# The last two blocks of a graph layer, written out in their own order on every engine

## The chip, the cores and the metric

The kernel runs on one core of a Trainium2 chip. The metric is the device time of one execution in microseconds (us). PE is TensorE, DVE is VectorE, ACT is ScalarE, POOL is GpSimd and SP is SyncE; each runs its own instructions in program order and meets the others through semaphores only.

## What is computed

The layer works on 2500 nodes of 256 features and 80,000 edges.

```
xn  = layernorm(x)
x   = x + gnn(xn) + mix(xn)          # gnn: mean over incoming edges @ W_l.T + xn @ W_r.T + b_r
                                     # mix: linear attention, LN, relu FF (256 -> 1024 -> 256), LN
w   = layernorm(x) @ wr + br         # one routing weight for each node
idx = top 1249 nodes by w
out = x + layernorm(x); at idx: + w * FFN(layernorm(x))   # gelu FFN, 256 -> 1024 -> 256
```

## The kernel before, in words

The nodes are 20 tiles (NT = 20) of 128 rows. After a first phase (norm, keys and values, sorting of the edges) one loop runs over the tiles with a pipeline of four stages: in step n the engines build the adjacency block of tile n (`one_hots` on DVE, `window` and the sum L1602/L1604 on PE), take tile n-1 (`t1`) through mean, attention and first norm, tile n-2 (`t2`) through the FF of 1024 hidden units (`to_hidden`, `relu`, `from_hidden`) and the second norm, and tile n-3 (`t3`) through the third norm and the routing weight. `steps` unrolls steps 0 to 4 and the last ones and loops over steps 5 to 18. Every engine has one function `mix` (POOL: `norm_tail`) that is run for steps 0 to 22; steps 20 to 22 only drain the pipeline, and there tile 19 (in the changed kernel `last`), 18 (`late`) and 17 (`third`) are finished. Nothing but the order in which `mix` names the stages and the semaphore waits sets the order of the work.

The routed FFN at the end takes its rows in five pairs of 128-row chunks. Chunks 0 to 5 come from tiles 0 to 15 alone (`FIRST` = 737 rows), so that their list can be found before the last tiles are done; this is lot 0. Lot 1 finds the rest once all 20 weights (`s["w"]`) are there. For each lot eight digits of a threshold are searched: DVE makes 16 counts for each partition (`count_over`, L1138 and L1143), PE adds them over the partitions (`count_over`, L1472), DVE reads the digit (`next_digit`, L1150). Then `masks` (L1163, L1164), on PE `ranks_within` and `ranks_across` with DVE's `totals` (L1168) between them, DVE's `slots` (from L1177), PE's `pick` (L1489), and `token_ids` (L1213 to L1216), which writes the list `sid` of row numbers. POOL then gathers the rows by `sid` (`gather_rows`, L552), PE turns them (`gathered`, L1638), ACT copies them (L777) and the FFN begins (`first_layer` L1650, `gelu` L784, `second_layer` L1661). The rounds of lot 0 are placed by hand at `if step == NT` and `if step == NT + 1` inside `mix`. Lot 1's rounds run under the FFN's first chunks.

On POOL four gathers stand in step 21, after tile 19's first norm and the third norm of tile 18, ahead of the second norm of tile 19 (`rs` L594). On ACT the third norms (L757) of all tiles stand ahead of `gathered(0)` (L777). On DVE `token_ids(0)` stands behind `norm3` of tile 18.

Of the kernel before, what the change touches and what calls it, by code (L numbers as in the profile page):

```python
# [4 lines left out]
P = 128  # L5
N = 2500
D = 256
DK = D // P
# [12 lines left out]
WG = 5  # L21
# [103 lines left out]
def gps_layer(nc, x, src, dst, w_l, w_r, w_q, w_k, w_v, w_o, w_1, w_2, f_1, f_2, rows, cols, out,  # L125
# [6 lines left out]
    with ctx:  # L132
# [16 lines left out]
        def sem(name):  # L149
# [179 lines left out]
            var rstd xn_ready x16 x16c xT xTc KV kvb kc kneg kexp kphi Q qb qneg qexp  # L329
            qphi acc kvm cov flag etr tot blkc oh win Aev agg num dnc rdx att atc aggr kvt kvtc mo moc T1 T1c OG  # L330
            og ogc ve1 r1 x1 gxb T2 T2c W1 rel W2 y1 ln2c ve2 r2 z1 x2 ve3 r3 ln3c
            xn2 wsum w base keys over cmp cnt_t digit mask tots totc pre slots ohb picked sids sidc wsc ybj T3 T3c F1 gel F2 yoc yo
            f_in w1_in ln1_in sh1 sh3 w1q w1t w1b w1n w1g w1h w1l w1r x1l xbg scop kcop rows2_in xnb x1b
# [20 lines left out]
        VSET = 16  # L354
# [97 lines left out]
        def _(pool):  # L452
# [108 lines left out]

            def norm_tail(st):
                t1, t2, t3 = st.back(1), st.back(2), st.back(3)
                if t3.real():

                    pool.wait_ge(s["ve3"], t3.done())
                    wait(pool, s["xn2"], t3.back(1).done())
                    G.tensor_tensor(shift[:, 2:3], mvs[:, 2, 0:1], minus_one[:, :], ALU.mult).then_inc(s["sh3"], 1)  # L568
                    G.tensor_tensor(rs[:, 2:3], ves[:, 2:3], minus_half[:, 0:1], ALU.pow).then_inc(s["sh3"], 1)
                    wait_apart(pool, s["sh3"], t3.done(2), (s["flag"], 1))  # L570
                    G.tensor_tensor(shift[:, 2:3], shift[:, 2:3], rs[:, 2:3], ALU.mult).then_inc(s["r3"], 1)
                    wait_apart(pool, s["xn2"], t3.done(), (s["flag"], 1))
                    G.tensor_tensor(xb[:, t3.par, D:2 * D], x2[:, :], xb[:, t3.par, 0:D], ALU.add).then_inc(s["base"], 1)  # L573
                if t1.real():

                    pool.wait_ge(s["ve1"], t1.done())
                    wait(pool, s["x1"], t1.back(1).done())
                    G.tensor_tensor(shift[:, 0:1], mvs[:, 0, 0:1], minus_one[:, :], ALU.mult).then_inc(s["sh1"], 1)  # L578
                    G.tensor_tensor(rs[:, 0:1], ves[:, 0:1], minus_half[:, 0:1], ALU.pow).then_inc(s["sh1"], 1)
                    wait_apart(pool, s["sh1"], t1.done(2), (s["flag"], 1))  # L580
                    G.tensor_tensor(shift[:, 0:1], shift[:, 0:1], rs[:, 0:1], ALU.mult).then_inc(s["r1"], 1)  # L581
                    pool.wait_ge(s["og"], t1.done())
                    wait(pool, s["x2"], t1.back(2).done())
                    G.tensor_tensor(gxb[:, t1.par, :], gx[:, :], cgb[:, :], ALU.add).then_inc(s["gxb"], 1)
                if st.j is None and st.n == NT + 1:
                    pool.wait_ge(s["sids"], 1)
                    pool.wait_ge(s["agg"], NT)
                    for u in range(2):
                        pool.wait_ge(s_bs[u], 16 * ET1 // 2)
                    gather_rows(0, 4)  # L590
                if t2.real():

                    pool.wait_ge(s["ve2"], t2.done())
                    G.tensor_tensor(rs[:, 1:2], ves[:, 1:2], minus_half[:, 0:1], ALU.pow).then_inc(s["r2"], 1)  # L594
                if t1.real():
                    pool.wait_ge(s["x1"], t1.done())
                    wait(pool, s["y1"], t1.back(1).done())
                    G.tensor_tensor(x1b[:, :], x1[:, t1.par, :], row["g1"], ALU.mult).then_inc(s["xbg"], 1)
                    wait_apart(pool, s["xbg"], t1.done(), (s["flag"], 1))
                    G.tensor_tensor(x1b[:, :], x1b[:, :], cb2[:, :], ALU.add).then_inc(s["x1b"], 1)  # L600
# [18 lines left out]
        def _(act):  # L619
# [7 lines left out]
            def qkv(st):  # L627
# [11 lines left out]
                if t.real():  # L639
# [7 lines left out]
                    A.activation(kneg[:, :], kb[:, :], ACT.Relu, scale=-1.0).then_inc(s["kneg"], 1)  # L647
# [4 lines left out]
                    A.activation(qneg[:, :], qb[:, :], ACT.Relu, scale=-1.0).then_inc(s["qneg"], 1)  # L652
                    act.wait_ge(s["kneg"], t.done())
                    wait(act, s["kphi"], t.back(1).done())
                    A.activation(kexp[:, :], kneg[:, :], ACT.Exp, scale=-1.0).then_inc(s["kexp"], 1)
                    act.wait_ge(s["qneg"], t.done())
# [54 lines left out]

            def mix(st):
# [12 lines left out]
                if a.real() and after_first(st):  # L725
                    adj_out(a, 0)
                    adj_out(a, 1)
                def relu(half):
                    act.wait_ge(s["W1"], t2.i * 2 + half + 1)
                    for m in range(half * HK // 2, (half + 1) * HK // 2):  # L730
                        i = A.activation(ht[:, m, :], pH[half][:, (m % 4) * P:(m % 4 + 1) * P], ACT.Relu,  # L731
                                         bias=b1c[:, m:m + 1], scale=w1rt[:, 1:2])
                    i.then_inc(s["rel"], 1)
                if t1.real():
                    act.wait_ge(s["dnc"], t1.done())
                    wait(act, s["T1"], t1.back(1).done())
                    A.activation(rd[:, :].rearrange("p (h f) -> p h f", h=HEADS),
                                 den[:, 1, :].unsqueeze(2).broadcast_to([P, HEADS, DH]), ACT.Copy).then_inc(s["rdx"], 1)
                if t2.real():
                    wait(act, s["W2"], t2.back(1).done())  # L740
                    relu(0)
                if t1.real():
                    act.wait_ge(s["T1"], t1.done())
                    wait(act, s["OG"], t1.back(1).done())
                    A.activation(at_t[:, :, :].rearrange("p k q -> p (k q)"), pX[:, 0:D], ACT.Copy).then_inc(s["T1c"], 1)
                if t2.real():
                    relu(1)
                if a.real() and after_first(st):
                    for w in range(2, 4):
                        adj_out(a, w)  # L750
                if t3.real():
                    act.wait_ge(s["r3"], t3.done())
                    wait(act, s["base"], t3.back(2).done())
                    if t3.j is not None or t3.n >= 2:
                        act.wait_ge(s_bs[t3.par], t3.half * 16)
                        act.wait_ge(s_os[t3.par], t3.half * 16)
                    A.activation(xb[:, t3.par, 0:D], x2[:, :], ACT.Identity, bias=shift[:, 2:3],  # L757
                                 scale=rs[:, 2:3]).then_inc(s["xn2"], 1)
                if a.real() and after_first(st):
                    for w in range(4, UPB):  # L760
                        adj_out(a, w)
                if t1.real():
                    act.wait_ge(s["r1"], t1.done())
# [990 lines left out]
```

## Time and profile before

| | us |
|---|---|
| median of 3 runs | 561.99 (561.83 to 562.16) |
| the profiled execution: own time | 560.37 |
| the profiled execution: span of the trace | 558.6 |
| PE busy | 508.6 (91%) |
| DVE busy | 428.5 (77%) |
| ACT busy | 254.8 (46%) |
| POOL busy | 218.0 (39%) |
| share of PE in the chain that ended last | 80% |

The times in the rows count from the start of the span. A line of a timeline has start, duration, engine, line of the kernel, operation, output and inputs; a bracket at its end says how long the engine sat idle before it and who released it. Matmul durations include the way through the array, so the distance from start to start is shorter than the duration.

### The profile page before, as it was taken

Reading aid. Unit: us, or ns where it says so; the run is one execution under the profiler, and the core shown is the slowest. Engines: PE = TensorE matmul, PEld = TensorE weight load, DVE = VectorE, ACT = ScalarE, POOL = GpSimd, SP = SyncE. Lnnn points to the kernel's source line nnn. Section 1 sums busy time; section 2 is a strip of 40 time slices with the busy share of each in tenths; the row PEclk is TensorE's granted clock in tenths of the full one; section 3 lists DMA queues with packets and bytes.
Section 4 is the critical chain, followed back from the end, with each engine's and each line's share of the span. In section 5 each row is a group of like instructions: output and inputs, shape, how many; then the busy total and the mean of one; then the engine's idle time right before and its main releaser. Section 6 shows DMA issues by size and latency. Waiting matters only on the chain.

```text
span 558.6 us, 13881 instructions
## 1 busy us (share of the span) xinstructions
PE 508.6 (91%) x4694; PEld 436.7 (78%) x4694; DVE 428.5 (77%) x1171; ACT 254.8 (46%) x702; POOL 218.0 (39%) x334
## 2 busy tenths in 40 slices
PE   1689899889999999999999999999999773999995
PEld 1357567568988999988999988999989662888884
DVE  4658999768899999899999999999898874374303
ACT  0337798535445555445555445555445322321230
POOL 5762632102445335444434444344453236003402
PEclk9979999899999999999999999999999987899999
DMA  8732422211411110011110111110120003101201
GB/s 261 252 119 79 149 77 76 68 39 36 146 58 58 60 58 23 33 56 56 56 53 13 46 56 56 56 37 27 49 71 31 29 0 114 52 1 46 79 6 38
DMA packets 30092, 36.61 MB, mean 66 GB/s; under 512 B 4008, under 2 KB 25333, under 8 KB 29930
## 3 DMA queue, kind: packets, MB, share of 16 engines
q1 hardware_dynamic: 26826, 29.90, 16.4%
q0 software_dynamic: 2128, 5.22, 3.0%
q10 hardware_dynamic: 1104, 1.06, 0.7%
q8 instruction: 19, 0.31, 0.2%
q14 instruction: 15, 0.12, 0.1%
HBM read 21.84 MB, written 14.32 MB: 65 GB/s over the span
## 4 chain that ended last, share of the span: by engine, by line
PE 80%; DVE 8%; DMA 4%; issue 3%; ACT 2%; POOL 2%; POOLq 0%; SPq 0%; DVEq 0%; ACTq 0%
PE bank L1508 12%; PE bank L1498 9%; PE bank L1602 8%; PE bank L1604 8%; PE bank L1463 8%; PE bank L1650 6%; PE bank L1661 5%; PE bank L1415 4%; PE bank L1567 3%; PE bank L1573 3%; PE bank L1576 3%; DMA f<-in_w 2%; PE bank L1423 2%; PE bank L1517 2%; DMA xn<-in_x 2%
## 5 line engine op out<-in xcount | busy, mean ns | idle before, releaser
L969 DVE TENSOR_TENSOR e<-iota_n,blk 128x1024 f16<-128x1024 f16 x320 | 184.2, 632 | 1.3 <-ACT blk L662 0.4
L1602 PE MATMUL bank<-xn,adj 128*128 128x257 f16 x400 | 92.6, 278 | 1.0 <-issue 0.9
L1604 PE MATMUL bank<-xn,adj 128*128 128x256 f16 x400 | 92.5, 277 | 0.0
L672 ACT ACTIVATE adj<-bank 128x320 f16<-128x320 f32 x152 | 58.5, 441 | 69.0 <-PE bank L1463 69.0
L1508 PE MATMUL bank<-w,hid 128*128 128x256 f32 x320 | 78.6, 389 | 0.0
L731 ACT ACTIVATE hid<-bank,colt,w1rt 128x128 f32<-128x128 f32 x160 | 59.9, 460 | 16.8 <-PE bank L1498 16.8
L1508 PEld LDWEIGHTS bank<-w,hid 128*128 128x128 f32 x320 | 57.9, 191 | 6.2
L1498 PE MATMUL bank<-x1t,w 128*128 128x128 f16 x960 | 58.4, 222 | 0.4 <-issue 0.4
L1463 PEld LDWEIGHTS bank<-e 128*128 128x128 f16 x1216 | 52.9, 99 | 6.5 <-issue 0.4
L1463 PE MATMUL bank<-e 128*128 128x80 f16 x1216 | 56.2, 202 | 0.3 <-ACT adj L672 0.3
L1498 PEld LDWEIGHTS bank<-x1t,w 128*128 128x128 f16 x960 | 55.5, 99 | 0.6 <-issue 0.5
L1604 PEld LDWEIGHTS bank<-xn,adj 128*128 128x128 f16 x400 | 39.6, 99 | 7.3
L1602 PEld LDWEIGHTS bank<-xn,adj 128*128 128x128 f16 x400 | 39.6, 99 | 7.3 <-issue 1.0
L1650 PE MATMUL bank<-e,f 128*128 128x256 f32 x160 | 39.9, 402 | 3.6 <-ACT e L777 3.6
L578 POOL TENSOR_TENSOR shift<-mvs,minus_one 128x1 f32<-128x1 f32 x20 | 11.6, 582 | 79.9 <-DVE ves L1054 79.9
L1415 PE MATMUL bank<-io,hid 128*128 128x512 f32 x80 | 41.5, 646 | 0.0
L568 POOL TENSOR_TENSOR shift<-mvs,minus_one 128x1 f32<-128x1 f32 x20 | 9.3, 467 | 81.3 <-DVE ves L1054 81.3
L1650 PEld LDWEIGHTS bank<-e,f 128*128 128x128 f32 x160 | 31.6, 202 | 8.4 <-ACT e L777 4.0
L784 ACT ACTIVATE e<-bank,colt 128x256 f32<-128x256 f32 x40 | 16.8, 470 | 41.2 <-PE bank L1650 41.2
L573 POOL TENSOR_TENSOR xb<-x,xb 128x256 f32<-128x256 f32 x20 | 21.7, 1086 | 30.0 <-ACT xb L757 30.0
L559 POOL DMA_INDIRECT out<-yo,sid x10 | 11.0, 1102 | 54.8 <-DVE yo L1309 53.3
L766 ACT ACTIVATE x<-r,shift,rs 128x256 f32<-128x256 f32 x20 | 12.0, 601 | 44.2 <-POOL shift L581 44.2
(237 smaller groups left out, 970.0 us busy)
## 6 DMA issues: line engine op xcount, KB each, us to landing
xq_d<-hid SPq DMA_DIRECT2D x40, 128.0 KB, 1.8
io<-xq_d SPq DMA_DIRECT2D x40, 128.0 KB, 2.1
xb_d<-xb SPq DMA_DIRECT2D x20, 256.0 KB, 2.0
io<-in_x SPq DMA_DIRECT2D x19, 128.0 KB, 2.1
out<-xb SPq DMA_DIRECT2D x19, 128.0 KB, 1.9
f<-in_f SPq DMA_DIRECT2D x2, 1024.0 KB, 7.0
xn<-in_x SPq DMA_DIRECT2D x3, 640.0 KB, 11.3
rowt<-in_rows SPq DMA_DIRECT2D x1, 1152.5 KB, 8.2
```

Source lines behind the costliest of these rows:

```text
L573: G.tensor_tensor(xb[:, t3.par, D:2 * D], x2[:, :], xb[:, t3.par, 0:D], ALU.add).then_inc(s["base"], 1)
L672: A.activation(adj[:, a.par, :, w * WPU * W:(w + 1) * WPU * W], pW[w % 2][:, 0:WPU * KEYS].rearrange("p (d c) -> p c d", c=NT), ACT.Copy). ...
L731: i = A.activation(ht[:, m, :], pH[half][:, (m % 4) * P:(m % 4 + 1) * P], ACT.Relu, bias=b1c[:, m:m + 1], scale=w1rt[:, 1:2])
L969: i = V.tensor_tensor(oh[:, w % OH, :, :].rearrange("p e (m r) -> p e m r", r=DUP), iota_n[:, 0:n].rearrange("p (m r) -> p m r", r=DUP).un ...
L1415: i = T.matmul(pKV[t.par][:, :], xt_s[:, t.par, k * P:(k + 1) * P], wkv[:, k, :], start=(k == 0), stop=(k == DK - 1))
L1463: i = T.matmul(pW[w % 2][:, v * KEYS:(v + 1) * KEYS], oh_s[:, w % OH, e, :], oh_k[:, w % OH, e, :], start=(j == 0), stop=(j == TPW - 1))
L1498: i = T.matmul(pH[m // 4][:, (m % 4) * P:(m % 4 + 1) * P], w_sb[:, wp, k, m * P:(m + 1) * P], xt[:, xp, k, :], start=(n == 0), stop=(n == ...
L1508: i = T.matmul(pY[:, 0:D], ht[:, m, :], w2[:, m, :], start=(m == 0), stop=(m == HK - 1))
L1602: T.matmul(pG[:, 0:D + 1], adj[:, a.par, c, :], xn16[:, c, D:2 * D + 1], start=(c == 0), stop=False)
L1604: i = T.matmul(pG[:, 0:D], adj[:, a.par, c, :], xn16[:, c, 0:D], start=False, stop=(c == NT - 1))
L1650: i = T.matmul(pF[g % 2][:, m % 2 * 2 * P:(m % 2 + 1) * 2 * P], f1[:, k, m * P:(m + 1) * P], x2t[:, q % 2, k, :], start=(k == 0), stop=(k ...
L1661: i = T.matmul(pR[u][:, 0:D], gt[:, q % 2, m, u * P:(u + 1) * P], f2[:, m, :], start=(m == 0), stop=(m == HK - 1))
```

## The change

The pipeline's function runs for 20 steps only. What steps 20 to 22 did is written out behind it, on each engine in an order of its own, for `last`, `late` and `third`. The stages' code becomes functions with the same operations. Beside that:

- PE: `mean_turned(last)` and `projections(last)` come ahead of the counts 3 and 4; count 5 comes behind both halves of `from_hidden(late)`; count 7 comes into the middle of `to_hidden(last)`; `ranks_across` between the halves of `from_hidden(last)`, `pick` behind them.
- DVE: `token_ids(0)` directly behind `slots(0)`, ahead of `after_ff(last)` and `norm3(late)`.
- POOL: two gathers, then `late`'s third norm and `last`'s second, then two gathers, `last`'s third norm, two gathers.
- ACT: the third norm of `last` goes behind the first `gelu`. One GELU of a single element in the idle time after `relu(last)` makes the table load come there.
- Semaphores: the ones for waits of an engine on itself are merged (`own`, `neg`, `sh1`, and `ln2c` and `ln3c` with 3 instead of 2 counts for each tile). The number of waits is the same.

```diff
             def norm2(t):
-                V.scalar_tensor_tensor(out=z1[:, :], in0=r2[:, :], scalar=mvs[:, 1, 0:1], in1=row["g2"], op0=ALU.subtract,
-                                       op1=ALU.mult).then_inc(s["z1"], 1)
-                dve.wait_ge(s["z1"], t.done())
+                lk = Chain(dve, s["ln2c"], 3, t.i)
+                lk.n = 2
+                lk(V.scalar_tensor_tensor(out=z1[:, :], in0=r2[:, :], scalar=mvs[:, 1, 0:1], in1=row["g2"],
+                                          op0=ALU.subtract, op1=ALU.mult))
...
 # POOL
-            steps(pool, NT + 3, norm_tail)
+            steps(pool, NT, norm_tail)
+            shift1(last)
+            shift3(third)
+            base(third)
+            root2(late)
+            scaled(last)
+            pool.wait_ge(s["sids"], 1)
+            pool.wait_ge(s["agg"], NT)
+            for u in range(2):
+                pool.wait_ge(s_bs[u], 16 * ET1 // 2)
+            gather_rows(0, 2)
+            shift3(late)
+            base(late)
+            root2(last)
+            gather_rows(2, 4)
+            shift3(last)
+            base(last)
             gather_rows(4, SURE)
...
 # ACT
-            steps(act, NT + 3, mix)
+            steps(act, NT, mix)
+            spread(last)
+            act.wait_ge(s["W2"], NT - 2)
+            relu(late, 0)
+            mean_out(last)
+            relu(late, 1)
+            first_norm(last)
+            third_norm(third)
+            act.wait_ge(s["W2"], NT - 1)
+            relu(last, 0)
+            relu(last, 1)
+            act.wait_ge(s["T1c"], NT)
+            A.activation(at_t[0:P, 0, 0:1], ones[:, 0:1], ACT.Gelu_apprx_tanh)
+            third_norm(late)
...
                     gelu(q, d)
+                    if q == 0 and d == 0:
+                        third_norm(last)
...
 # DVE
-            steps(dve, NT + 3, mix)
+            steps(dve, NT, mix)
+            next_digit(0, 1)
+            count_over(0, 2)
+            heads_and_mean(last)
+            next_digit(0, 2)
+            count_over(0, 3)
+            queries(last)
+            next_digit(0, 3)
+            count_over(0, 4)
+            after_attention(last)
+            next_digit(0, 4)
+            count_over(0, 5)
+            stats3(third)
+            next_digit(0, 5)
+            count_over(0, 6)
+            low_of_turned(last)
+            next_digit(0, 6)
+            count_over(0, 7)
+            after_ff(late)
+            next_digit(0, 7)
+            masks(0)
+            norm3(third)
+            norm2(late)
+            totals(0)
+            stats3(late)
+            slots(0)
+            token_ids(0)
+            after_ff(last)
+            norm3(late)
+            norm2(last)
+            stats3(last)
+            norm3(last)
...
 # PE
-            steps(pe, NT + 2, mix)
+            steps(pe, NT, mix)
+            to_hidden(late, 2)
+            mean_turned(last)
+            count_over(0, 3)
+            projections(last)
+            count_over(0, 4)
+            pe.wait_ge(s["y1"], NT - 2)
+            from_hidden(late, 0)
+            from_hidden(late, 1)
+            count_over(0, 5)
+            turned(last)
+            count_over(0, 6)
+            to_hidden(last, 7)
+            ranks_within(0)
+            pe.wait_ge(s["y1"], NT - 1)
+            from_hidden(last, 0)
+            ranks_across(0)
+            from_hidden(last, 1)
+            pick(0)
```

The functions named there hold what `mix` and `norm_tail` held. The two of PE that are moved furthest:

```diff
+            def mean_turned(t1):
+                pe.wait_ge(s["aggr"], t1.done())
+                wait(pe, s["x1l"], t1.back(1).done())
+                if not after_first(t1):
+                    pe.wait_ge(s["scop"], WG)
+                pe.wait_ge(s["rdx"], t1.done())
+                for k in range(DK):
+                    T.transpose(pG[:, k * P:(k + 1) * P], rd[:, k * P:(k + 1) * P], ident[:, :])
+                for k in range(DK):
+                    i = T.transpose(pX[:, k * P:(k + 1) * P], at_in[:, k, :], ident[:, :])
+                i.then_inc(s["T1"], 1)
+
+            def projections(t1):
+                pe.wait_ge(s_xt[t1.par], (t1.half + 1) * 16)
+                for k in range(DK):
+                    T.matmul(pN[:, D:2 * D], xts[:, t1.par, k * P:(k + 1) * P], wrr[:, k, :], start=(k == 0),
+                             stop=False)
+                pe.wait_ge(s["T1c"], t1.done())
+                for k in range(DK):
+                    T.matmul(pN[:, D:2 * D], at_t[:, k, :], wl[:, k, :], start=False, stop=(k == DK - 1))
+                pe.wait_ge(s["att"], t1.done())
+                for k in range(DK):
+                    i = T.matmul(pN[:, 0:D], qn[:, k, :], wo[:, k, :], start=(k == 0), stop=(k == DK - 1))
+                i.then_inc(s["OG"], 1)
```

## Rows read from the trace of the kernel before

**Rows 1.** Busy time by stretch: us, PE, PEld, DVE, ACT, POOL, PEclk, DMA share, GB/s.

```profile
301.00:318.00 17.00, 16.95 (x195) 15.30 (x192) 15.55 (x41) 8.76 (x24) 7.78 (x11) 1.00 0.14 46
435.25:473.05 37.80, 22.07 (x186) 18.89 (x185) 24.58 (x94) 9.67 (x25) 13.33 (x24) 0.89 0.16 50
...
473.05:478.10 5.05, 5.05 (x12) 4.07 (x13) 3.69 (x13) 2.09 (x3) 2.54 (x3) 0.50 0.52 165
...
473.05:545.00 71.95, 71.05 (x346) 60.30 (x346) 27.25 (x93) 20.18 (x45) 13.75 (x13) 0.96 0.12 38
```

**Rows 2.** Timeline of ACT at the FFN's start: start, us, engine, line.

```profile
471.92 0.60 ACT L757 ACTIVATE xb<-x,shift,rs 128x256 f32<-128x256 f32 x1 [10.31 <-POOL shift L571]
472.43 0.58 ACT L777 ACTIVATE e<-bank 128x512 f32<-128x512 f32 x1
473.02 1.28 ACT L784 ACT_TABLE_LOAD   x1
```

**Rows 3.** Timeline of POOL: the second gather of pair 0.

```profile
464.84 0.95 POOL L552 DMA_INDIRECT xn<-xb_d,sid  x1 [0.30 <-issue]
```

**Rows 4.** Timeline of PE around the FFN's start.

```profile
458.97 0.55 PE L1489 MATMUL bank<-adj 128*128 128x12 f16 x16
...
468.40 1.09 PE L1638 MATMUL bank<-ident,xn 128*128 128x128 f32 x4 [5.25 <-DMA xn<-xb_d,sid]
473.05 7.99 PE L1650 MATMUL bank<-e,f 128*128 128x256 f32 x24 [3.57 <-ACT e L777]
```

**Rows 5.** Timeline of DVE: slots(0) begins; token_ids(0) begins.

```profile
455.07 0.16 DVE L1177 TENSOR_SCALAR need<-bank 128x1 f32<-128x1 f32 x1 [0.74 <-PE bank L1483]
...
462.60 0.16 DVE L1213 COPY stok<-bank 128x12 f32<-128x12 f32 x1
```

**Rows 6.** Timeline of DVE from the last adjacency sum to totals(0).

```profile
436.87 0.16 DVE L1033 TENSOR_SCALAR den<-bank 128x8 f32<-128x8 f32 x1
...
437.92 0.42 DVE L1052 BATCH_NORM_STATS2 bn<-x 128x6 f32<-128x256 f32 x1
...
438.72 0.17 DVE L1150 SCALAR_TENSOR_TENSOR dig_j<-bank,grid 128x16 f32<-128x16 f32 x1
...
445.00 0.41 DVE L1107 CUSTOM_DVE_ANT_0 yb<-xb,rowt 128x256 f32<-128x256 f32 x1
...
445.57 0.43 DVE L1062 TENSOR_TENSOR r<-bank,xn 128x256 f32<-128x256 f32 x1
...
447.05 0.16 DVE L1150 SCALAR_TENSOR_TENSOR dig_j<-bank,grid 128x16 f32<-128x16 f32 x1
...
448.87 0.17 DVE L1150 SCALAR_TENSOR_TENSOR dig_j<-bank,grid 128x16 f32<-128x16 f32 x1 [0.49 <-PE bank L1472]
...
450.69 0.42 DVE L1081 TENSOR_TENSOR r<-bank,x1b 128x256 f32<-128x256 f32 x1 [0.47 <-PE bank L1508]
...
452.32 0.23 DVE L1164 TENSOR_SCALAR mk<-low_key,top 128x16 f32<-128x16 f32 x1
...
452.98 0.83 DVE L1095 SCALAR_TENSOR_TENSOR x<-z,rs,gxb 128x256 f32<-128x256 f32 x1
...
454.06 0.27 DVE L1168 COPY totb<-bank 40x128 f32<-40x128 f32 x1
```

**Rows 7.** Timeline of PE in the same stretch.

```profile
437.32 1.50 PE L1498 MATMUL bank<-x1t,w 128*128 128x128 f16 x24
...
448.44 0.40 PE L1472 MATMUL bank<-sums,ones 128*128 128x16 f32 x2 [1.03 <-DVE sums L1143]
448.68 1.97 PE L1508 MATMUL bank<-w,hid 128*128 128x256 f32 x8
...
454.39 0.65 PE L1483 MATMUL bank<-tri,totb 40*128 40x41 f32 x2 [1.20 <-DVE totb L1168]
```

**Rows 8.** Timeline of ACT in the same stretch.

```profile
441.31 1.50 ACT L731 ACTIVATE hid<-bank,colt,w1rt 128x128 f32<-128x128 f32 x4
...
448.51 0.60 ACT L766 ACTIVATE x<-r,shift,rs 128x256 f32<-128x256 f32 x1 [5.22 <-POOL shift L581]
```

More of the change, by code:

```diff
@@ L585, in norm_tail @@
[L585 to L590, printed above, removed]
+                    shift3(t3)
+                    base(t3)
+                if t1.real():
+                    shift1(t1)
                 if t2.real():
-                    pool.wait_ge(s["ve2"], t2.done())
-                    G.tensor_tensor(rs[:, 1:2], ves[:, 1:2], minus_half[:, 0:1], ALU.pow).then_inc(s["r2"], 1)
+                    root2(t2)
@@ L595, in norm_tail @@
                 if t1.real():
[L596 to L600, printed above, removed]
-            pool.wait_ge(s["const"], NCONST)
-            steps(pool, NT + 3, norm_tail)
+                    scaled(t1)
@@ new lines, in _ @@
+            pool.wait_ge(s["const"], NCONST)
+            steps(pool, NT, norm_tail)
+            last, late, third = Tile(NT - 1), Tile(NT - 2), Tile(NT - 3)
+            shift1(last)
[9 more added lines that the diff above has]
+            shift3(late)
@@ L724, in mix @@
                     act.wait_ge(s["kcop"], WG)
-                if a.real() and after_first(st):
+                if after_first(st):
                     adj_out(a, 0)
                     adj_out(a, 1)
[L728 to L733, printed above, removed]
@@ L734, in mix @@
                 if t1.real():
[L735 to L738, printed above, removed]
+                    spread(t1)
                 if t2.real():
                     wait(act, s["W2"], t2.back(1).done())
-                    relu(0)
+                    relu(t2, 0)
@@ L742, in mix @@
                 if t1.real():
-                    act.wait_ge(s["T1"], t1.done())
-                    wait(act, s["OG"], t1.back(1).done())
-                    A.activation(at_t[:, :, :].rearrange("p k q -> p (k q)"), pX[:, 0:D], ACT.Copy).then_inc(s["T1c"], 1)
+                    mean_out(t1)
                 if t2.real():
[L747 to L750, printed above, removed]
+                    relu(t2, 1)
@@ L751, in mix @@
+                if after_first(st):
+                    adj_out(a, 2)
+                    adj_out(a, 3)
                 if t3.real():
[L752 to L758, printed above, removed]
@@ L1173, in slots @@
                 nb = (SURE, REST)[lot]
-                lk = Chain(dve, s["slots"], 9, lot)
+                lk = own
                 dve.wait_ge(s["pre"], lot + 1)
@@ L1625, in _ @@
-            steps(pe, NT + 2, mix)
+                pe.wait_ge(s["Aev"], a.i * UPB + UPB)
+                wait(pe, s["att"], a.back(1).done())
+                for c in range(NT):
+                    T.matmul(pG[:, 0:D + 1], adj[:, a.par, c, :], xn16[:, c, D:2 * D + 1], start=(c == 0),
+                             stop=False)
+                    i = T.matmul(pG[:, 0:D], adj[:, a.par, c, :], xn16[:, c, 0:D], start=False, stop=(c == NT - 1))
+                    if t1.real() and c == NT // 2 - 1:
+                        turned(t1)
+                    if step == NT - 1 and c == NT // 2 - 1:
+                        count_over(0, 0)
@@ new lines, in mix @@
+                i.then_inc(s["agg"], 1)
+                if not after_first(a):
+                    pe.wait_ge(s["kvm"], 1)
+                    heads(a)
+                    for k in range(DK):
+                        i = T.transpose(bank[0][:, k * P:(k + 1) * P], kvm[:, k, :], ident[:, :])
+                    i.then_inc(s["kvt"], 1)
+                    for g in range(1, WG):
+                        if g == WG - 1:
+                            pe.wait_ge(s["kvtc"], 1)
+                            for k in range(DK):
+                                i = T.matmul(bank[1][:, k * D:(k + 1) * D], kvt[:, k, :], wo[:, k, :], start=True, stop=True)
+                            i.then_inc(s["mo"], 1)
+                        transpose_edges(g)
```

297 lines of the change are left out of this document (121 added, 176 removed).

## The prediction

> **What bounds the kernel now.** I first cut the span into stretches [rows 1]. In the steady loop PE is busy 16.95 of 17.00 us, DVE 15.55: PE is the bound, and DVE has 1.45 us to spare. The change touches no operation there. In the FFN, from 473.05 on, PE is busy 71.05 of 71.95 us: whatever comes there later follows from when it begins. Between the two, from the last adjacency sum at 435.25 to the first FFN matmul at 473.05, PE has 22.07 us of work in 37.80. That stretch is latency, and it is the one that is rewritten. So the question is when the FFN begins, and I read backwards from there along the chain.
>
> The FFN's first matmul waited for ACT [rows 4]. ACT had copied the turned rows from 472.43, and ahead of that copy in its queue stood the third norm of the last tile, for which it had sat idle 10.31 us [rows 2]. The rows themselves were turned from 468.40 to 469.49, released by the gather's landing [rows 4]. The gather that this waited for was issued at 464.84 [rows 3]. The list of row numbers was read by DVE from 462.60 on, but `pick` had it ready at 458.97 + 0.55 = 459.52 [rows 4, 5]: three us went on the third norm of tile 18 in front. And `slots` began at 455.07 [rows 5]. So there are three places to gain: before `slots`, between `pick` and the reading, and in ACT's queue.
>
> **First part: until slots begins.** Up to 436.87 nothing differs. The building stones are distances between starts [rows 6, 7]: mean of the tile 437.92 - 436.87 = 1.05; `stats3` 0.80 (437.92 to 438.72); `norm3` 0.57 (445.00 to 445.57); `after_attention` 1.48 (445.57 to 447.05); a digit and its count 1.39 until PE's sum (447.05 to 448.44), 0.43 more until DVE can read the next digit (448.87), of which DVE itself is held about 1.3; `after_ff` with digit 7 and both masks 1.86 (450.69 to 452.32 + 0.23). On PE eight f32 matmuls of 256 columns occupy some 1.75 (1.97 with the last one's way out), 24 of `to_hidden` 1.4, the four transposes half of the 1.09 that they take at the lower clock [rows 4, 7].
>
> - DVE reads digit 2 at 436.87 + 1.05 = 437.9 (before: 438.72, behind `stats3`), and count 3 reaches PE at 439.3. PE's second half of `to_hidden(late)` ends at 437.32 + 1.4 = 438.7, the transposes at 439.2, count 3 follows at once, then 12 matmuls of the projections, 2.65, until 442.2; their result is out at 442.35. Before, DVE took it at 445.57, so tile 19 is 3.2 us ahead. ACT's copy of the mean and DVE's `queries` come at 439.3 to 439.8 and lie under the matmuls with wrr; what is late next is count 4, ready at 441.6 and held on PE until 442.15. `after_attention` hides that.
> - DVE: `after_attention` 442.35 to 443.85, digit 4, its count sums out at 445.2. On PE count 5 stands behind both halves of `from_hidden(late)`, 3.5 us from 442.4 on: 445.9. Digit 5 at 446.3 (before 447.05); `stats3(third)` lies in this wait.
> - Digit 6: 446.3 + 1.82 = 448.1 (before 448.87). `turned(last)` on PE at 446.1 needs ACT's x1: before, 448.51 + 0.60 came 2.06 after DVE's statistics ended [rows 6, 8], here 443.85 + 2.06 = 445.9. That is covered by 0.2 only; any more goes one to one into digits 6 and 7. `low_of_turned` fits under count 6.
> - PE starts `to_hidden(last)` at 448.1; count 7 is there at 449.5, as the first 24 matmuls end. DVE goes on with `after_ff(late)` at 449.4 and has the masks at 449.4 + 1.86 = 451.25 (before 452.55). PE ends `to_hidden(last)` at 451.1, so `ranks_within` has no delay: 451.3 to 451.8. `from_hidden(last, 0)` until 453.6, and `ranks_across` only then; it took 0.68 from its start until DVE went on (454.39 to 455.07 [rows 5, 7]), part of it at the lower clock; half of that gives 453.95.
> - DVE meanwhile: `norm3` 0.57, `norm2` 1.3 (0.66 until its second operation, 452.32 to 452.98, and 0.83 at most for that [rows 6]), `totals` 0.3, `stats3(late)` 0.80: from 451.15 to 454.1. ACT's relus of tile 19 (1.50 for four [rows 8]) end at 451.1 and 452.7, ahead of their matmuls by 0.7 and 1.2.
>
> `slots` begins at 454.1 instead of 455.07: **-0.97**. Of 3.2 us won on tile 19 so little is left since the eight rounds on DVE and PE stay one chain. Bounds: nothing gained, if one of the close covers fails, 0; 453.95 if PE alone decided, -1.12.
>
> The 0.83 of norm2's last operation stood beside POOL's scaling of x1, and it will again. The Trainium skill (GPSIMD Engine Reference, Specifications) says that the two engines share their SBUF interfaces, with contention where DVE reads two SBUF inputs; the row agrees, as an operation of three SBUF inputs took 0.83. By the rule DVE is free at 454.1; without it at 453.75, and PE's 453.95 would set the start: 0.15 us apart.
>
> **Second part: reading the list.** From the start of `slots` to `pick` it is 458.97 - 455.07 = 3.90, the same operations. `pick` took 0.55. Then DVE waits for nothing: `token_ids` at 454.1 + 3.9 + 0.55 + 0.05 = 458.6, before 462.60: 4.0 earlier, of which 0.97 was counted: **-3.03**. POOL has `scaled(last)` behind it by about 453 (it waits for tile 18's `after_ff` at 449.8 and its root). From `token_ids` to the issue of the second gather 464.84 - 462.60 = 2.24, to its landing 468.40 - 464.84 = 3.56 more. Both are the same: 458.6 + 5.8 = 464.4. That four gathers become two changes nothing for the first pair: it was issued first before too. What it gives is that POOL is free 2.5 us sooner for the third norm of `late`, for which DVE and ACT now wait behind the list; ACT is done with it at about 463.6, ahead of the copy.
>
> **Third part: ACT's queue.** Before, 473.05 - 469.49 = 3.56 from turned rows to the FFN. Now the copy runs at once: 0.62 (472.43 to 473.05) and a few hundredths: **-2.90**. The late norm of the last tile has to come between the first two GELUs; eight matmuls at the lower clock are 2 x 1.75 = 3.5 us, the next eight (7.99 - 3.5) / 2 = 2.25 [rows 4], a pair of GELUs some 0.8 (an estimate from the relus' 1.50 for as many columns, less two starts), and the norm takes 0.60: 1.4 us of room for it. POOL gets to the second pair of gathers at about 465.2 and, at 0.95 + 0.30 each [rows 3], to the last tile's third norm at 467.7; with some 1.1 us for its three small operations the norm can run from 468.8 on, and runs at 466.15 + 3.5 + 0.8 = 470.5. Its weight on DVE follows at 471.7, and lot 1's first count some 3.6 later (two row products, the keys, a count of 1.39), at 475.3. PE asks for that after 24 matmuls, 4 transposes and 16 more, 12 us into the FFN, at 478.1: covered by 2.8. The second pair of gathers has landed by 471.3 and is wanted after 24 matmuls, at 474.1.
>
> **Costed at nothing.** The GELU table's 1.28 [rows 2] ran under the first FFN matmuls already, as the load ended at 474.30 and the first eight matmuls had ended at 476.6. Early or late is worth 0; only without that cover would it be 1.28. The extra GELU of one element lies in ACT's idle time. The merged semaphores leave every wait in place. At the half-rate start, PEclk is 0.50 (1.2 GHz) from 473.05 to 478.10 [rows 1], after a PE that had been idle but for four transposes; this costs half of 5.05, 2.5 us. PE will again have had little to do, so I leave it; bounds: none of it (2.5 more gained), and one as long again (2.5 less).
>
> **Sum.** 0.97 + 3.03 + 2.90 = 6.9 us. The profiled execution, 560.37 for a span of 558.6, would be 553.5. The median of the runs is 1.6 above it, and I take the same difference: 561.99 - 6.9 = 555.1.
>
> **The rivals.**
> - *The forecast*, gain 5.4 to 8.4 us, 553.6 to 556.6: 0.70.
> - *PE's clock falls while the search runs.* `to_hidden(last)` and `from_hidden(last, 0)` twice as slow: +1.4, +1.4, +1.75 and 0.3 ahead of `slots`, less about 0.4 (DVE comes to digit 7 and to `slots` a little after PE), some 4.4 later: gain 2.5, 559.6. For it: PE is not full there. Against it: before, PE had gaps of 1.03 and 1.20 us in front of rows of this stretch [rows 7], more than there are now, and the mean granted clock from 435.25 to 473.05 was 0.89 even so [rows 1]. 0.12.
> - *The GELU set lacks Identity.* Before, only a copy and GELUs ran behind the load, so no row shows it. Then the norm between the GELUs brings two loads of 1.28 plus itself, 3.2 against 1.4 of room: 1.8 lost, 556.9. 0.03. The Trainium skill (ScalarE: Activation LUTs, Table sets: the hidden batching unit) says that cheap functions such as relu, copy and identity are in every set, against this rival. It puts a switch at 2.66 with a drain; by that the loss would be 4.5 and the time 559.6. No run here shows it yet.
> - *More than forecast*, the half-rate start shorter by most of its length: gain above 8.4, below 553.6: 0.06.
> - *It does not bring the start forward*: the search's chain or a later wait for lot 1's counts takes it back. Break-even for the latter is 2.5 + 6.9 = 9.4 us of lateness. 562: 0.04.
> - *Slower*, by one mechanism: the merged semaphores have other multiples of the tile number, and inside the loop each such wait on DVE may need one more register instruction. The place is the 20 blocks. It shows only beyond DVE's 1.45 us of room, and outweighs the gain from 0.35 us more per block: 1.8 us for two waits. At 2.0 us: 20 x 0.55 - 6.9 = +4.1, 566. Against it: the count of waits and their operations is the same. 0.05.
>
> **How the numbers follow.** What can be told from no change is 0.2%, 1.1 us. Faster: 0.70 + 0.12 + 0.03 + 0.06 = 0.91; same 0.04; slower 0.05. The range 553.0 to 558.6 holds the forecast, the table rival, half of the larger gains and a third of the clock's: 0.80.
>
> **What would show it.** `slots` starting near 454.1, `token_ids` within 0.1 us of `pick`, the second gather near 460.8, turned rows near 464.4, the first FFN matmul near 466.1; ACT's table load at about 453; one load of the GELU set only; the loop's period unchanged. I am wrong if x1 of the last tile comes after 446.1 by much, if PEclk leaves 1.00 between 448 and 456, or if the first pair of gathers lands later than 3.6 us after its issue.

## The result and the profile after

The changed kernel took 551.98 us (median of 4 runs, 551.08 to 553.02), the kernel before, beside it, 562.08 (561.83 to 563.64): a ratio of 0.9835 with a 95% interval of 0.9802 to 0.9868. The forecast was 555.1 with a range of 553.0 to 558.6, so the time lies 1.0 below the range. The profiled execution took 551.08 for a span of 549.3, against 560.37 for 558.6 before. A second set of 6 runs of the changed kernel, in the experiments below, had a median of 553.92.

The first view cuts both spans alike: 9 us of the first phase, then 327.80 us from the first adjacency matmul on (to 0.08 ahead of the last one), from the last `den` to the FFN's first matmul, and the FFN (columns as in [rows 1]). The kernel before:

```profile
33.00:42.00 9.00, 7.32 (x37) 5.35 (x38) 4.73 (x15) 2.88 (x10) 5.10 (x22) 0.81 0.23 74
107.10:434.90 327.80, 324.48 (x3613) 292.98 (x3614) 292.48 (x760) 162.86 (x433) 136.81 (x200) 0.99 0.16 51
436.87:473.05 36.18, 20.85 (x168) 17.74 (x165) 23.03 (x89) 9.67 (x25) 13.33 (x24) 0.88 0.17 52
473.05:558.60 85.55, 78.23 (x378) 66.30 (x378) 31.71 (x106) 20.18 (x45) 17.66 (x17) 0.96 0.12 38
```

The changed kernel, in the same view:

```profile
33.00:42.00 9.00, 7.81 (x58) 6.64 (x57) 5.95 (x17) 4.82 (x17) 5.90 (x24) 1.00 0.22 74
104.50:432.30 327.80, 324.42 (x3613) 292.94 (x3614) 292.63 (x761) 162.86 (x433) 137.17 (x200) 0.99 0.16 51
434.26:463.90 29.64, 19.54 (x168) 16.31 (x166) 22.65 (x84) 10.86 (x25) 10.83 (x19) 0.91 0.12 40
463.90:549.30 85.40, 77.99 (x378) 66.07 (x378) 32.56 (x111) 19.42 (x45) 20.09 (x22) 0.96 0.15 46
```

From the first to the last adjacency matmul it is 327.89 before (107.09 to 434.98) and 327.83 after (104.55 to 432.38), and the FFN lasts 85.40 instead of 85.55. The rewritten stretch went from 36.18 to 29.64: **-6.54**, where the prediction had -6.9. But everything in it also starts 2.61 earlier (434.26 instead of 436.87). The first adjacency matmul already starts at 104.5 instead of 107.1 (2.54 earlier), in code that the change hardly touches, and the first row of each table shows where to look: PE's granted clock is 0.81 there in the one and 1.00 in the other.

The rewritten stretch by DVE's timeline of the changed kernel (start, us): the last `den`, the digits 2, 4, 5 and 6, the second mask, the start of `slots` and the reading of the list.

```profile
434.26 0.15 DVE L1087 TENSOR_SCALAR den<-bank 128x8 f32<-128x8 f32 x1
...
435.31 0.16 DVE L1206 SCALAR_TENSOR_TENSOR dig_j<-bank,grid 128x16 f32<-128x16 f32 x1
...
441.31 0.16 DVE L1206 SCALAR_TENSOR_TENSOR dig_j<-bank,grid 128x16 f32<-128x16 f32 x1
...
443.64 0.17 DVE L1206 SCALAR_TENSOR_TENSOR dig_j<-bank,grid 128x16 f32<-128x16 f32 x1 [0.17 <-PE bank L1530]
...
445.48 0.18 DVE L1206 SCALAR_TENSOR_TENSOR dig_j<-bank,grid 128x16 f32<-128x16 f32 x1 [0.16 <-PE bank L1530]
...
448.53 0.23 DVE L1219 TENSOR_SCALAR mk<-low_key,top 128x16 f32<-128x16 f32 x1
...
450.12 0.83 DVE L1150 SCALAR_TENSOR_TENSOR x<-z,rs,gxb 128x256 f32<-128x256 f32 x1
...
451.87 0.15 DVE L1232 TENSOR_SCALAR need<-bank 128x1 f32<-128x1 f32 x1
...
456.37 0.17 DVE L1268 COPY stok<-bank 128x12 f32<-128x12 f32 x1 [0.64 <-PE bank L1547]
```

Its PE: the last search product ahead of `slots`, `pick`, the turned rows, the FFN.

```profile
451.20 0.41 PE L1541 MATMUL bank<-tri,totb 40*128 40x41 f32 x2
...
455.70 0.56 PE L1547 MATMUL bank<-adj 128*128 128x12 f16 x16 [2.17 <-DVE adj L1256]
462.13 1.09 PE L1705 MATMUL bank<-ident,xn 128*128 128x128 f32 x4 [5.86 <-DMA xn<-xb_d,sid]
463.90 4.63 PE L1717 MATMUL bank<-e,f 128*128 128x256 f32 x10 [0.69 <-ACT e L831]
```

And its ACT: the table load now lies in an idle stretch, and the copy of the turned rows runs as soon as they are out.

```profile
450.36 1.28 ACT L826 ACT_TABLE_LOAD   x1
451.65 0.20 ACT L826 ACTIVATE at_t<-ones 128x1 f32<-128x1 f32 x1
460.69 0.60 ACT L762 ACTIVATE xb<-x,shift,rs 128x256 f32<-128x256 f32 x1 [8.84 <-POOL shift L569]
463.25 0.60 ACT L831 ACTIVATE e<-bank 128x512 f32<-128x512 f32 x1 [1.96 <-PE bank L1705]
467.72 0.84 ACT L838 ACTIVATE e<-bank,colt 128x256 f32<-128x256 f32 x2 [3.87 <-PE bank L1717]
468.44 0.60 ACT L762 ACTIVATE xb<-x,shift,rs 128x256 f32<-128x256 f32 x1
```

The three terms, as distances within each profile: from `den` to `slots` 17.61 instead of 18.20, -0.59 (forecast -0.97); from `slots` to the reading 4.50 instead of 7.53, -3.03 (forecast -3.03); from the reading to the turned rows 5.76 instead of 5.80; from these to the FFN 1.77 instead of 4.65, -2.88 (forecast -2.90). Together -6.54. The distance from the reading to the turned rows holds the gathers' landing; it lies between 5.75 and 6.06 over all profiles, so a difference of 0.3 there is scatter.

### The profile page after: what moved, and what is told of

The parts are those of the page before. It is cut to its first block, busy times and chain, and to the rows that moved or that the text cites. A ratio compares the mean times of both kernels' runs of the same rounds, so it can differ in the third digit from the quotient of the medians.

```text
span 549.3 us, 13890 instructions
## 1 busy us (share of the span) xinstructions
PE 505.5 (92%) x4694; PEld 433.8 (79%) x4694; DVE 429.0 (78%) x1171; ACT 255.3 (46%) x703; POOL 219.6 (40%) x334
## 4 chain that ended last, share of the span: by engine, by line
PE 81%; DVE 6%; DMA 4%; issue 4%; ACT 2%; POOL 1%; POOLq 0%; SPq 0%; DVEq 0%; ACTq 0%
PE bank L1569 12%; PE bank L1559 9%; PE bank L1648 8%; PE bank L1650 8%; PE bank L1521 8%; PE bank L1717 7%; PE bank L1728 5%; PE bank L1473 4%; PE bank L1605 3%; PE bank L1612 3%; PE bank L1609 3%; DMA f<-in_w 2%; PE bank L1481 2%; PE bank L1578 2%; DMA xn<-in_x 2%
## 5 line engine op out<-in xcount | busy, mean ns | idle before, releaser
L1559 PE MATMUL bank<-x1t,w 128*128 128x128 f16 x960 | 57.2, 219 | 0.4 <-issue 0.4
L1559 PEld LDWEIGHTS bank<-x1t,w 128*128 128x128 f16 x960 | 54.3, 98 | 0.5 <-issue 0.5
L536 POOL TENSOR_TENSOR xn<-xn,rowt 128x256 f32<-128x256 f32 x20 | 19.7, 995 | 28.7 <-DVE xn L998 28.6
```

The source lines that it names most:

```text
L1559: i = T.matmul(pH[m // 4][:, (m % 4) * P:(m % 4 + 1) * P], w1[:, wp, k, m * P:(m + 1) * P], x1t[:, xp, k, :], start=(n == 0), stop=(n == l ...
```

## The experiments

Each kernel ran beside the kernel before. There are four sets, each on one chip with its own runs of the kernel before: e1 to e4; e0, e5, e7 and e8; e6, e9 and e10; e11. A ratio is always to the kernel before of the same set.

**Do the merged semaphores shorten the first phase?** The one edit that reaches it was put into the kernel before, alone:

```
- A.activation(kneg[:, :], ...).then_inc(s["kneg"], 1)
+ A.activation(kneg[:, :], ...).then_inc(s["neg"], 1)
- A.activation(qneg[:, :], ...).then_inc(s["qneg"], 1)
- act.wait_ge(s["kneg"], t.done())
+ A.activation(qneg[:, :], ...).then_inc(s["neg"], 1)
+ act.wait_ge(s["neg"], t.i * 2 + 1)
- act.wait_ge(s["qneg"], t.done())
+ act.wait_ge(s["neg"], t.i * 2 + 2)
- V.tensor_reduce(out=w1tot[:, 0:1], ...).then_inc(s["w1t"], 1)
- dve.wait_ge(s["w1t"], 1)
+ link(V.tensor_reduce(out=w1tot[:, 0:1], ...))
```

> The kernel before, with nothing of the last blocks changed: only the merged waits of the first phase are taken over (kneg and qneg counted in one semaphore, the reduction of w1tot linked). Theory 'clock': the 2.56 us that the changed kernel won between 33 and 42 us of its span are an extra half-rate stretch of PE and a later landing of a weight load in the one execution profiled, with no cause in the code; this kernel then has the time of the kernel before, within 0.2%, and its first adjacency matmul begins anywhere between 104.5 and 107.1. Theory 'waits': the merged semaphores shorten the first phase; this kernel is then 2.5 us faster than before and begins that matmul near 104.5.

561.60 us, ratio 1.0008 (0.9985 to 1.0030): no gain, and at most some 1 us either way. Its first adjacency matmul was at 107.2. The reverse, the changed kernel with these semaphores apart again:

> The changed kernel with the first phase's semaphores apart again, as before; all else as changed. Theory 'clock': same time as the changed kernel, some 10 us under before (whatever made up the first phase's part stays spread over executions). Theory 'waits': 2.5 us slower than the changed kernel, some 7 us under before, with the first adjacency matmul near 107.1. Theory 'layout' (the shorter code in the last blocks shifts something of the first phase, such as a load): 10 us under before and that matmul near 104.5.

553.28 us, ratio 0.9873 (0.983 to 0.9916), 7.7 under before, with the first adjacency matmul at 107.3 and 29.8 from `den` to the FFN: taken alone, the figures that theory 'waits' expected. But e1 speaks against that theory, and so do the next two. The kernel before once more, with no edit:

> The kernel before once more, unchanged, for a second profile of it. Theory 'clock': its first adjacency matmul need not begin at 107.1 again; times come in steps of some 1.7 us, one for each half-rate stretch of PE in the first phase. Theories 'waits' and 'layout': it begins at 107.1 again within 0.3.

559.90 us (557.46 to 562.93), ratio 0.9996 (0.9975 to 1.0018). The profiled execution had its first adjacency matmul at 104.2, with 36.2 us from `den` to the FFN: so the kernel before also has the short first phase at times. The changed kernel, run again in another set, had the long one:

> The changed kernel once more, for more executions of it. So far unchanged copies of the kernel before ran from 557.5 to 562.9, and the stretch ahead of the first adjacency matmul took 107.2 or 104.4 us whatever the code. Theory 'clock': the changed kernel spreads as widely, its median over more runs is 6.5 us under before (554.5 beside 561), and 552.0 was a sample with mostly short first phases. Theory 'all real': its median stays 10 us under before, 552 or less.

553.92 us (552.51 to 556.42), ratio 0.9890 (0.9852 to 0.9929); the first adjacency matmul at 107.9, and 29.8 from `den` to the FFN. The two swap places. PE's timeline of the first phase, this execution of the changed kernel:

```profile
36.14 1.95 PE L1428 MATMUL bank<-ln1c,f 128*128 128x1 f32 x16 [1.68 <-DVE w1sq L923]
37.95 0.41 PE L1465 MATMUL bank<-ident,xn 128*128 128x128 f32 x2
38.20 3.03 PE L1473 MATMUL bank<-io,hid 128*128 128x512 f32 x4
```

The same of e3, the kernel before:

```profile
34.15 1.95 PE L1370 MATMUL bank<-ln1c,f 128*128 128x1 f32 x16 [1.04 <-DVE w1sq L867]
35.96 0.41 PE L1407 MATMUL bank<-ident,xn 128*128 128x128 f32 x2
36.21 1.88 PE L1415 MATMUL bank<-io,hid 128*128 128x512 f32 x4
```

PE stands before the 16 small products of `offset_of_hidden` until DVE has summed the squares of the FF's first weights (`w1sq`). After a wait of 1.68 the next four products of 512 columns took 3.03 instead of 1.88: the half-rate clock. Over the eleven profiles with this order, PE's clock from 33 to 42 us was 1.00 in four (first adjacency matmul at 104.2, 104.5, 104.8, 106.3) and 0.66 to 0.82 in seven (107.1 to 108.7), kernels before and changed in both sets. The wait alone doesn't sort them: 1.27 stood in one of the seven, 1.60 in one of the four. Nor does the tail: of the three with the old one, one had the short phase, of the eight with the new one, three.

**Take the wait away.** The offset products one step later, in the changed kernel:

```
- if st.n == 7:
+ if st.n == 8:
...
- if st.n in (5, 6):
+ if st.n in (6, 7):
...
-     offset_of_hidden((st.n - 5) * 4 + m)
+     offset_of_hidden((st.n - 6) * 4 + m)
```

> The changed kernel with the 32 small matmuls of the offsets of the hidden bias (L1428 there) one step later in the first phase, so that PE does not stand still for them: it waited 1.7 us for DVE's squares in the profiles whose first phase took 107.2 and 1.0 to 1.3 in those with 104.5. Theory 'the wait lets the clock fall': the second half-rate stretch is gone in every execution, the first adjacency matmul begins at 103 to 104.5, and the spread of the times shrinks by 2.5 us. Theory 'chance': both lengths still occur.

549.82 us, ratio 0.9822 (0.9785 to 0.9859), 4.1 below e0 of the same set. The narrower spread that was expected did not come: 547.04 to 552.19, against 552.51 to 556.42 in e0. In PE's timeline the products follow with no wait, and the next ones run at full rate:

```profile
35.96 0.61 PE L1489 MATMUL bank<-oh 128*128 128x129 f32 x4
36.41 1.84 PE L1428 MATMUL bank<-ln1c,f 128*128 128x1 f32 x16
38.11 0.41 PE L1465 MATMUL bank<-ident,xn 128*128 128x128 f32 x2
38.36 1.88 PE L1473 MATMUL bank<-io,hid 128*128 128x512 f32 x4
```

The first adjacency matmul is at 101.8, earlier than the 103 to 104.5 expected. From it to the last one it is 326.64 instead of 327.83, but that is not the edit: with it e10 has 328.40 and e11 328.26, and e1 without it 326.58. In e1 and e8 the second tile's adjacency matmuls begin 18.8 after the first's, in the other twelve profiles 19.9 to 20.5. This is a second place where executions differ. The same three lines in the kernel before, with nothing of the change:

> This is the kernel before with nothing of the change, and only the sixteen-matmul offset reductions of the first phase one step later. First-phase theory (the spread of 2.5 to 3 us in the time of every kernel arises where PE waits for these reductions, and has nothing to do with the rewritten tail): no wait before the sixteen reductions near 36 us; the first adjacency matmul begins near 102 instead of 104.2 to 107.9; one half-rate stretch less; the time falls by about 4, as it did for the changed kernel (553.92 to 549.82): ratio 0.993, near 557; from the last den to the FFN's first matmul still 36.2 us. Rival (the earlier first phase came from an execution drawn well, or it is worth something only with the new tail): ratio 0.997 to 1.000, first adjacency matmul at 104 to 107.

556.07 us (554.06 to 557.57), ratio 0.9916 (0.9888 to 0.9944): 4.1 below the 560.19 beside it. First adjacency matmul at 102.0, 36.2 from `den` to the FFN. So moving the products is worth 4 us whichever tail the kernel has. Not all of this is the clock: against the four profiles that kept 1.00 (105.0 in the mean) the three with the edit (101.8, 102.0 and 102.3) are still 2.9 ahead. There the wait before the products is gone, and PE's wait near 60 us for the one-hot columns (`oh`) fell from 1.72 to 0.18, while the one behind it, for `flag`, rose from 0.52 to 1.47.

**Where does the second term come from?** The list read behind `norm3(late)` again, and POOL's third norm of `late` ahead of the gathers:

```
+ shift3(late)
+ base(late)
  pool.wait_ge(s["sids"], 1)
...
- shift3(late)
- base(late)
...
+ norm3(late)
  token_ids(0)
- norm3(late)
```

> The changed kernel with the list read behind the third norm of tile 18, as before: on DVE norm3(late) ahead of token_ids(0), and on POOL tile 18's third norm ahead of the gathers. By the prediction's second term this gives back 3.0 us: token_ids near 459.4 instead of 456.4, the FFN near 466.9, 7 us under before instead of 10. If the list's place is worth nothing (its rival: the gathers are late anyway), the time stays that of the changed kernel.

552.88 us, ratio 0.9882 (0.9844 to 0.992). From `den` to the FFN 30.5, only 0.8 above the 29.64, where 3.0 was expected. In DVE's timeline `norm3(late)` waits for nothing, and the list is read 0.55 after it starts:

```profile
454.07 1.80 DVE L1251 TENSOR_TENSOR adj<-iota_n,adj 128x2048 f16<-128x2048 f16 x1
...
456.54 0.42 DVE L1164 CUSTOM_DVE_ANT_0 yb<-xb,rowt 128x256 f32<-128x256 f32 x1
...
457.09 0.16 DVE L1268 COPY stok<-bank 128x12 f32<-128x12 f32 x1
```

`stats3(late)` was still ahead of `slots` there, and POOL and ACT had done the norm meanwhile. Even the 0.8 is hardly the place of the reading. `pick` ran from 456.48 to 457.04, so the list was read as soon as it was there, and `norm3(late)` filled the wait. `pick` itself was late because DVE's operation of 2048 columns took 1.80 instead of 1.23, beside POOL's sum for that norm (0.72 from 454.06). Of the 0.8, 0.51 is this, and the other 0.30 lies in the gathers' landing. With the statistics behind `slots` as well (on DVE `stats3(late)` and `norm3(late)` between `slots` and `token_ids(0)`):

> The changed kernel with both of the moves around the list undone: stats3(late) behind slots(0) and the list read behind norm3(late), POOL's third norm of tile 18 ahead of the gathers, as before. With the list alone moved back the FFN came only 0.7 us later, where 3.0 was predicted. Theory 'statistics': what freed the list was that tile 18's statistics are taken before slots, so its norm is done when pick ends; with both undone the list is read 3.0 us later than in the changed kernel and the FFN starts 3.0 later (32.7 from the last tile's first DVE operation). Theory 'never 3.0': it stays at 0.7 (30.4).

555.54 us, ratio 0.9909 (0.9873 to 0.9944); from `den` to the FFN 32.5, 2.9 above. DVE's timeline:

```profile
453.92 0.16 DVE L1232 TENSOR_SCALAR need<-bank 128x1 f32<-128x1 f32 x1 [0.50 <-PE bank L1541]
...
458.57 0.15 DVE L1108 TENSOR_SCALAR ves<-mvs 128x1 f32<-128x1 f32 x1
460.50 0.43 DVE L1164 CUSTOM_DVE_ANT_0 yb<-xb,rowt 128x256 f32<-128x256 f32 x1 [1.77 <-ACT xb L762]
...
461.44 0.16 DVE L1268 COPY stok<-bank 128x12 f32<-128x12 f32 x1
```

From `slots` to the reading it is 7.52 again, as before the change (7.53): the two moves together carry the 3.03. The counterpart of e4, the statistics behind `slots` but the list still read ahead of `norm3(late)`, is in e10 below. DVE's timeline there:

```profile
448.44 0.16 DVE L1232 TENSOR_SCALAR need<-bank 128x1 f32<-128x1 f32 x1 [0.57 <-PE bank L1542]
...
453.09 0.15 DVE L1108 TENSOR_SCALAR ves<-mvs 128x1 f32<-128x1 f32 x1
453.16 0.16 DVE L1268 COPY stok<-bank 128x12 f32<-128x12 f32 x1
```

That is 4.72 from `slots` to the reading, 0.22 more than 4.50: the statistics fill the wait for `pick`. So the 3 us do not split into parts: with either move in place most of them stay, and they are lost only with both undone. (e10 moves other things too; the 4.72 is one distance of its profile, in which the operations between are the same.)

**ACT's queue.** `third_norm(last)` ahead of the copy of the turned rows:

```
+ third_norm(last)
...
- if q == 0 and d == 0:
-     third_norm(last)
```

> The changed kernel with the last tile's third norm ahead of the copy of the gathered rows on ACT, as before. By the prediction's third term the FFN starts when that norm is done: its shift is ready at 466.4 in the changed kernel's profile, so norm to 467.0, copy, FFN at 467.6 instead of 463.9: 3.7 us slower. Rival (the rows come too late for the queue to matter): no difference.

557.20 us, ratio 0.9931 (0.9904 to 0.9957), 3.3 above e0 of the same set; 33.3 from `den` to the FFN, 3.6 above. ACT's timeline has the old picture [rows 2] back, an idle wait and then the copy in its shadow:

```profile
470.56 0.60 ACT L762 ACTIVATE xb<-x,shift,rs 128x256 f32<-128x256 f32 x1 [5.13 <-POOL shift L569]
471.07 0.58 ACT L832 ACTIVATE e<-bank 128x512 f32<-128x512 f32 x1
```

**Four gathers in one go** (`gather_rows(0, 2)` becomes `gather_rows(0, 4)`, and `gather_rows(2, 4)` goes):

> The changed kernel with all four gathers ahead of tile 18's third norm on POOL. The prediction says that the pairs give nothing to the first gather, but that ACT needs tile 18's norm before the copy: that norm goes from 461.3 to 461.3 + 2.6 = 463.9 while the turned rows are there at 463.2, so the FFN starts 0.7 later. Rival (the pairs are worth their full 2.5 us): 2.5 slower; rival (two gathers share the DMA engines with the first pair and delay its landing): 1 us or more.

553.92 us, ratio 0.9879 (0.9842 to 0.9915), the same as e0; in the profile 30.1 from `den` to the FFN, 0.3 to 0.4 more. The pairs are worth half of what was expected of them (0.7), and less than the runs can tell.

**The early table load** (the GELU of one element left out):

> The changed kernel without the GELU of one element. The prediction costs the early table load at nothing: the load then comes behind the copy of the gathered rows, under the first eight FFN matmuls (3.8 us at the lower clock), and the time is that of the changed kernel. Rival (the load is on the way to the first GELU): 1.3 us slower. Read from the profile: the distance from the last tile's first DVE operation to the FFN's first matmul (29.6 to 29.8 in the two profiles of the changed kernel) and on to the end.

555.14 us (552.80 to 555.25), ratio 0.9879 (0.9845 to 0.9914). The load runs behind the copy, and the first GELU begins at 471.71, 3.82 after the FFN's first matmul at 467.89; with the early load it is 467.72 - 463.90 = 3.82 as well. Worth nothing, as costed; from `den` to the FFN it is 29.8 as in e0, and the ratio is that of e0 well within its interval.

```profile
467.24 0.60 ACT L829 ACTIVATE e<-bank 128x512 f32<-128x512 f32 x1 [2.12 <-PE bank L1703]
467.85 1.28 ACT L836 ACT_TABLE_LOAD   x1
471.71 0.84 ACT L836 ACTIVATE e<-bank,colt 128x256 f32<-128x256 f32 x2 [2.57 <-PE bank L1715]
```

**A version with both.** e8, and the rounds of the search further ahead, among the last adjacency matmuls and the projections, with `stats3(late)` behind `slots` (excerpt):

```
- if step == NT - 1 and c == NT // 2 - 1:
+ if step == NT - 1 and c == 4:
...
+ if step == NT - 1 and c == 13:
+     count_over(0, 1)
...
- to_hidden(late, 2)
+ to_hidden(late, {2: [2], 7: [3]})
...
- projections(last)
- count_over(0, 4)
+ projections(last, 4)
```

> A version meant to beat both kernels: the changed kernel with the offsets' matmuls one step later in the first phase (worth 3 to 4 us in the run before this) and the search's rounds earlier: PE's counts 0 and 1 inside the last adjacency sum, 2 and 3 inside to_hidden(late), 4 inside the projections, 5 and 6 around the second half of from_hidden(late), 7 after a quarter of to_hidden(last), ranks_across ahead of from_hidden(last), and tile 18's statistics in the wait for pick. Worked out from the distances in the rows, slots begins 1.5 to 2.4 us earlier after the last tile's first DVE operation; so 1.5 to 2.4 us under the kernel with the offsets alone, 12 to 13 under before. Rival (the rounds only trade one wait for another, since DVE and PE must also do the last tile's work): within 0.5 us of it.

547.85 us (546.16 to 549.99), ratio 0.9768 (0.9731 to 0.9805), the lowest median of the study. What the search part adds is not shown by the times: the ratios of e8 and e10 are of two sets, and their intervals overlap. In the profiles `slots` starts 16.9 after `den` instead of 17.6, 0.7 earlier where 1.5 to 2.4 was expected. `den` is a poor mark here, since two counts now stand inside the last adjacency sum. From the first adjacency matmul (102.3) to the FFN's first (460.7) it is 358.4, the same as in e8 (101.8 to 460.2), but e8's profile has the short second tile. The changed kernel's own two profiles need 359.4 and 359.5 for this distance. That points to about 1 us for the search part, from one profile.

## Why the prediction missed

What it said of the rewritten stretch held, each term of the sum within 0.4; it went wrong on what it took as given.

- **"Up to 436.87 nothing differs"** is the step that failed. The code there is the same but for the semaphores, and e1 shows no gain from these, but the time isn't the same: the first adjacency matmul came between 104.2 and 108.7 in the eleven profiles with this order. The profile that the sum started from had the long first phase, the execution after it the short one. The miss of 3.12 by parts: 2.61 there, 0.15 in the FFN, 0.72 as the median of the runs lay 0.90 above the profiled time and not 1.6, less 0.36 of the tail. The three runs of before spanned 0.33 us, and I read this as the spread; over all sets 81 runs of the kernel before went from 556.8 to 563.6. Both ends of the range should have been some 2 us wider. Why an execution gets one or the other first phase stays open.
- **The result against a repeat.** With e0 the change is worth 560.68 - 553.92 = 6.8 us, with e2, which differs only in the first phase's semaphores, 7.7; both intervals are some 2 us wide to either side. In its own stretch it is 6.54, or 6.4 by e0's profile, which is the sharper figure. The 10.1 us of the first measurement hold a draw of first phases; the forecast's 6.9 was the change.
- **Until slots: -0.59 instead of -0.97.** The digits came at 1.05, 7.05, 9.38 and 11.22 after `den`, where the working had 1.0, 7.0, 9.4 and 11.2. The masks were 0.1 later than forecast. DVE then took 3.20 from `norm3(third)` to `slots` instead of 2.95. The mis-sized part is `norm3`: 0.94 (448.67 to 449.61) instead of 0.57, as its sum of one column took 0.56 beside POOL's product of 256 columns. The row that the working used had POOL idle and 0.16 there; before, the same sum took 0.56 for the last two tiles. PE's product began at 16.94 instead of 16.7 after `den`. `slots` waited for nothing [DVE's timeline above], so DVE's queue decided, by little. In e9, which takes 0.80 of statistics off DVE there, `slots` came only 0.20 earlier and waited 0.50 for PE: the two are as close as the prediction had them. The operation of three inputs took 0.83 again.
- **The reading: -3.03, right in size, and its cause is enough by itself.** The prediction gave it to the place of `token_ids(0)`; by e10 that place alone brings all but 0.22. What the prediction did not see is that `stats3(late)` ahead of `slots`, which it costed as 0.80 of DVE's time only, hides the norm just as well: by e4 it does so wherever the list is read. One of the two would nearly have done.
- **ACT's queue: -2.88 against -2.90**, and e5 gives it back. The late norm sits between the GELUs 4.54 after the FFN's start (forecast 4.35), and the FFN is not longer (85.40), so lot 1's counts were covered.
- **Costed at nothing:** the table load (e6) and the merged semaphores (e1, e2) were. The half-rate start stayed: the granted clock was 0.50 from 463.9 on, for 4.7 us instead of 5.05.
- **The rivals.** PE's clock did not fall in the search (it was 1.00 from 434 to 455, and its mean in the stretch rose from 0.88 to 0.91), and no cost showed in the loop (327.89 and 327.83). Identity brought no second load of the GELU set: the norm at 468.44 follows a GELU directly. The Trainium skill (ScalarE: Activation LUTs, Table sets: the hidden batching unit) puts identity in every set, and this trace agrees.

## What to carry to other kernels

Before a sum is made against one profiled execution, cut it into stages and ask which of them an execution can draw differently; a stage with short waits on PE and a half-rate stretch behind them is one. Where two profiles differ there, the change is read from distances inside its own stretch. When an order is rewritten, undo the moved parts one at a time and then in pairs: the reading moved back cost 0.8, with the statistics 2.9, and with the statistics alone moved back (e10) the list came 0.2 later. A part that costs little when it is undone alone may still be enough by itself. And a wait of 1 to 2 us in a busy phase can be worth more than itself: here 4 us for three lines, in either kernel, as the clock stays up and later waits move too.

## What the runs showed of the hardware

- With a wait of 1.0 to 1.7 us on PE near 35 us the same code had two outcomes: a granted clock of 1.00 or of 0.66 to 0.82 from 33 to 42 us, and a first adjacency matmul at 105.0 against 107.8 in the mean. With the wait gone it was 1.00 in all three profiles (e8, e10, e11). Why the same weight load lets DVE begin at 29.8 in one execution and at 31.5 in another, and why waits of like length end in both clocks, stays open.
- A DVE operation of 2048 columns took 1.80 beside POOL's 0.72 us sum of 256 columns and 1.23 without it (e4; changed kernel and e9). One of a single column took 0.56 beside POOL's 0.81 us product of 256 columns (changed kernel, 449.13) and 0.16 with POOL idle (e10, 447.46).
- The load of the GELU table took 1.28, and the next operation of ACT began 0.01 after its end (450.36 + 1.28 = 451.64, and 451.65).
- Two gathers issued back to back were 1.40 apart on POOL (457.23 and 458.63), and the turned rows followed 3.50 after the second issue.
